# Layers 2 and 3 in one block each on shared transposed tiles; causal mask added on VectorE, scores handled in pairs

## The edit

In the causal stage the mask becomes a float tile, the second matmul goes, and VectorE adds the mask to the diagonal 128 columns of both heads of a query tile in one operation, then reduces both heads in one. TensorE and VectorE hand over pairs: one signal for each two pieces. Two constants of the order move by one (results of the group before after pieces 1 and 3 instead of 0 and 2, the copy of the results after piece 3 instead of 2).

```diff
-    FIRST, LAST, MOVE, RES = (5, 7), (0, 2), 2, 5
+    FIRST, LAST, MOVE, RES = (5, 7), (1, 3), 3, 5
...
-                pe.wait_ge(maxed, PAIRS * g + n + 1)
-                pe.matmul(score[n % 4][:, 0:width], qT[r][0:USED, h, t * P:(t + 1) * P], kT[r][0:USED, h, 0:width], start=True, stop=True)
-                pe.matmul(score[n % 4][:, t * P:width], ident16[:, :], mask[:, :], start=False, stop=True,
-                          skip_group_check=True).then_inc(scored, 1)
+                if h == 0:
+                    pe.wait_ge(maxed, SETS * g + n // H + 1)
+                mm = pe.matmul(score[n % 4][:, 0:width], qT[r][0:USED, h, t * P:(t + 1) * P], kT[r][0:USED, h, 0:width], start=True, stop=True)
+                if h == H - 1:
+                    mm.then_inc(scored, 1)
...
-            def maximum(g, n):
-                t, h = tile_head(n)
-                dve.wait_ge(scored, PAIRS * g + n + 1)
-                dve.tensor_reduce(maxima[:, h, t:t + 1], score[n % 4][:, 0:P * (t + 1)], AX.X, ALU.max).then_inc(maxed, 1)
+            over_heads = mask[:, :].rearrange("p (h s) -> p h s", h=1).to_broadcast([P, H, P])
+            def mask_and_maximum(g, m):
+                t, _ = tile_head(H * m)
+                first = 512 * (H * m % 4)
+                scores = room.psum[:, first:first + 512 * H].rearrange("p (h s) -> p h s", h=H)
+                diagonal = scores[:, :, t * P:(t + 1) * P]
+                dve.wait_ge(scored, SETS * g + m + 1)
+                dve.tensor_tensor(diagonal, diagonal, over_heads, ALU.add).then_inc(masked, 1)
+                dve.wait_ge(masked, SETS * g + m + 1)
+                dve.tensor_reduce(maxima[:, :, t], scores[:, :, 0:P * (t + 1)], AX.X, ALU.max).then_inc(maxed, 1)
```

```diff
+    def x_final(dve, b):
+        dve.wait_ge(added, PER * (b + 1) + 1)
+    return x_final, (finished, GROUPS + 1)
...
+        if space_free is not None:
+            sp.wait_ge(*space_free)
         sp.dma_start(raw[:, :, :], weights).then_inc(landed, DMA)
...
-                            with stage_room(k) as room:
-                                woven, weigh = weave_route(k, "rt3", room, xT, dram["router3"], EXPERTS3, 4, weight, straight=True)
-                                made, buffers, _ = stage_norm(k, "n7", xT=xT, joined=room, woven=woven)
+                with stage_room(k) as room:
...
+                    x_final, attended = attend(3, room, xT, queries3)
+                    woven, weigh = weave_route(k, "rt3", room, xT, dram["router3"], EXPERTS3, 4, weight, straight=True, space_free=attended)
+                    made, buffers, _ = stage_norm(k, "n7", xT=xT, joined=room, woven=woven, before=x_final, banks_free=attended)
...
+                              between=route3, scale=..., stream_made=[attended])
```

More of the change, by code:

```diff
@@ L1303, in stage_attend_causal @@
     LOADS, PUTS = 2 * PARTS, H
-    FIRST, LAST, MOVE, RES = (5, 7), (0, 2), 2, 5
+    FIRST, LAST, MOVE, RES = (5, 7), (1, 3), 3, 5
     MASKED = -1e30
     TURNS = 3
+    SETS = PAIRS // H
     with stage_room(k) as room:
@@ L1321, in stage_attend_causal @@
         gap = sb("gap", [P, PAIRS])
-        ident16, mask = sb("ident16", [P, P], BF16), sb("mask", [P, P], BF16)
+        mask = sb("mask", [P, P])
         score, scoreT, res = room.banks[0:4], room.banks[4:4 + TURNS], room.banks[7]
@@ L1366, in _ @@
             pool.memset(split[:, :, :, :].bitcast(F32), 0.0).then_inc(cleared, 1)
-            pool.memset(ident16[:, :], 0.0).then_inc(cleared, 1)
             pool.memset(mask[:, :], 0.0).then_inc(cleared, 1)
-            pool.wait_ge(cleared, 3)
-            pool.affine_select(out=ident16[:, :], in_=ident16[:, :], compare_op=ALU.not_equal, fill=1.0, base=0,
-                               pattern=[[-1, P]], channel_multiplier=1).then_inc(consts, 1)
+            pool.wait_ge(cleared, 2)
             pool.affine_select(out=mask[:, :], in_=mask[:, :], compare_op=ALU.is_ge, fill=MASKED, base=0,
                                pattern=[[-1, P]], channel_multiplier=1).then_inc(consts, 1)
-        CONSTS = 2
+        CONSTS = 1
         @block.sync
@@ L1478, in turn_results @@
                 mm.then_inc(turned_res, 1)
-            pe.wait_ge(consts, CONSTS)
             for g in range(LEAD):
@@ L1575, in _ @@
             for g in range(LEAD):
-                for n in range(PAIRS):
-                    maximum(g, n)
+                for m in range(SETS):
+                    mask_and_maximum(g, m)
                 if g < 2:
@@ L1583, in slot @@
                     split_maxima(s + 2, place + 2)
-                for n in range(PAIRS):
+                for m in range(SETS):
                     if ahead >= LEAD:
-                        maximum(s + LEAD, n)
-                    if n == RES and not is_first(s):
+                        mask_and_maximum(s + LEAD, m)
+                    if m == RES // H and not is_first(s):
                         finish(s - 1)
@@ L1591, in _, with stage_attend_shared @@
             finish(GROUPS - 1)
-def stage_attend_shared(k, nm, ctx_g, q_hi, q_lo, k_hi, k_lo, tops, factor, queries):
+def stage_attend_shared(k, nm, xT, ctx_g, q_hi, q_lo, k_hi, k_lo, tops, factor, queries, room):
     HD, H, PARTS = HEAD2, 4, 3
@@ new lines, in stage_attend_shared, with sb @@
+    ctx, block = room.memory, room.block
+    def sb(name, shape, dt=F32):
+        return k.sb(ctx, f"{nm}_{name}", shape, dt)
+    qT = [sb(f"qT{r}", [P, 2, S], F32R) for r in range(SLOTS)]
+    kT = [sb(f"kT{r}", [P, S], F32R) for r in range(SLOTS)]
+    vals = [sb(f"vals{r}", [P, TB, OW]) for r in range(2)]
+    probs = [sb(f"probs{n}", [P, S]) for n in range(RING)]
+    resT = sb("resT", [P, S])
+    maxima, inv = [sb(f"maxima{r}", [P, H, TB]) for r in range(2)], sb("inv", [P, TB, H])
+    split = sb("split", [P, H, 2, TB], F32R)
@@ new lines, in stage_attend_shared @@
+    across = [sb(f"across{r}", [P, 2 * H * TB]) for r in range(2)]
+    result = sb("result", [P, TB, H * HD])
+    score, scoreT, res = room.banks[0:4], room.banks[4:4 + TURNS], room.banks[7]
+    turn = room.tiles(4 + (RES + 1) % TURNS)
+    landed, put = ([k.sems(ctx, nm, f"{n}{r}")[0] for r in range(SLOTS)] for n in ("landed", "put"))
+    (cleared, consts, spilled, scored, maxed, max_split, max_turned, max_out, scoredT, exped, valued, vals_kept, res_moved, turned_res,
+     inv_made, finished, added) = k.sems(
+        ctx, nm, "cleared consts spilled scored maxed max_split max_turned max_out scoredT exped valued vals_kept res_moved turned_res "
+        "inv_made finished added")
@@ new lines, in head_tile, with half, set_of, turn_of @@
+    def head_tile(n):
+        return n // (PAIRS // 2), 1 - n % 2, n % (PAIRS // 2) // 2
+    def half(par, count):
+        return slice(HALF * par, HALF * par + count)
+    def set_of(n):
+        return sum(first <= n for first, _ in SETS) - 1
+    def turn_of(n):
+        return (n if n <= RES else n + 1) % TURNS
+    @block.vector
+    def _(dve):
+        for r in range(SLOTS):
+            dve.memset(kT[r][:, :].bitcast(F32), -1.0).then_inc(cleared, 1)
+        for r in range(2):
+            dve.memset(vals[r][:, :, :], 0.0).then_inc(consts, 1)
+        dve.wait_ge(consts, 2)
+        for r in range(2):
+            dve.memset(vals[r][:, :, HD:HD + 1], 1.0).then_inc(consts, 1)
@@ new lines, in stage_attend_shared, with _, spill, load @@
+    made, before = queries(room, xT)
+    @block.sync
+    def _(sp):
+        def spill(b):
+            sp.wait_ge(made, before + TB * (b + 1))
+            part = slice(b * S, (b + 1) * S)
+            for dst, src in zip((q_hi, q_lo), xT):
+                sp.dma_start(dst.rearrange("(c p) t -> p c t", p=P)[:, :, part], src[:, :, part].bitcast(F32)).then_inc(spilled, DMA)
+        def load(g):
+            b, n = g // PER, g % PER
+            r, tokens = g % SLOTS, slice(b * S, (b + 1) * S)
+            if n == 0:
+                sp.wait_ge(spilled, 2 * DMA * (b + 1))
+            for par in range(2):
+                for i, src in enumerate((q_hi, q_lo, q_hi)):
+                    at = HALF * par + HD * i
+                    rows = src[n * H * HD:(n + 1) * H * HD, tokens].rearrange("(jj par d) t -> par d jj t", jj=2, par=2)
+                    sp.dma_start(qT[r][at:at + HD, :, :].bitcast(F32), rows[par]).then_inc(landed[r], DMA)
+                for i, src in enumerate((k_hi, k_hi, k_lo)):
+                    at = HALF * par + HD * i
+                    sp.dma_start(kT[r][at:at + HD, :].bitcast(F32), src[n * HD:(n + 1) * HD, tokens]).then_inc(landed[r], DMA)
+        def send_max(g):
+            sp.wait_ge(max_turned, g + 1)
+            sp.dma_start(tops[g % 4, :, :], across[g % 2][:, :]).then_inc(max_out, DMA)
+        def put_max(g):
+            r = g % SLOTS
+            sp.wait_ge(max_out, DMA * (g + 1))
+            rows = tops[g % 4, :, :].rearrange("(b h o t) i -> h o t b i", b=TB, h=H, o=2)
+            for jj in range(2):
+                for par in range(2):
```

(240 more changed lines are left out.)

306 lines of the change are left out of this document (4 added, 302 removed).

## The computation

```python
# layer 1: causal, 16 heads of 32
scores = jnp.einsum('bhqd,bhkd->bhqk', qh, kh) * inv_sqrt_d
scores = jnp.where(causal, scores, jnp.finfo(scores.dtype).min)
attn = jax.nn.softmax(scores, axis=-1)
out = jnp.einsum('bhqk,bhkd->bhqd', attn, vh)
...
# layers 2 and 3: 32 query heads on 8 key/value heads of 16, no mask; k = v = ctx_512
scores = jnp.einsum('bkgsd,bktd->bkgst', qh, kh) / scale
weights = jax.nn.softmax(scores, axis=-1)
out = jnp.einsum('bkgst,bktd->bkgsd', weights, vh)
...
x = x + _L2_xattn_ref(_layernorm(x, axis=-1), ctx_512, ctx_512)
x = x + _L2_ffn_ref(_layernorm(x, axis=-1), ...)      # routed experts, top 2 of 8, and a shared one
x = x + _L3_xattn_ref(_layernorm(x, axis=-1), ctx_512, ctx_512)
x = x + _L3_ffn_ref(_layernorm(x, axis=-1), ...)      # 8 experts, top 4
```

## Baseline

| | |
|---|---|
| time, median of 3 (range) | 3641.54 us (3637.69 to 3655.68) |
| profiled execution, its own time | 3655.66 us |
| its span | 3653.9 us, granted TensorE clock 0.913 |
| busy, whole span | PE 84%, DVE 61%, ACT 48%, POOL 15% |
| causal stage, 700 to 930 us, busy of 230.00 us | PE 227.22, PEld 126.97, DVE 145.64, ACT 108.30, POOL 97.99 |
| same stretch | granted clock 0.93, DMA share 0.58 |
| causal maxima (L1551) | 256 reductions, 699.1 to 928.7 us; idle before them for the mask matmul (L1447) 38.7 us |
| last work of the two shared attentions' output (L1841) | 2000.5 and 3233.7 us |

### Profiler output for the unedited kernel

How to read it: one execution, slowest core, us unless ns; L and a number is a source line. 1 busy time by engine, 2 the same in 40 slices (tenths; PEclk the granted TensorE clock), 3 DMA queues, 4 the chain that set the end, 5 groups by cost and what they waited for, 6 DMA issues and landing times. The chain is left out here.

```text
span 3653.9 us, 54942 instructions
## 1 busy us (share of the span) xinstructions
PE 3081.5 (84%) x15744; PEld 2113.5 (58%) x15744; DVE 2217.6 (61%) x3833; ACT 1749.4 (48%) x3082; POOL 546.9 (15%) x1150
## 2 busy tenths in 40 slices
PE   4379997899843999658997789999897899979998
PEld 2167886655632888523332577888786333338886
DVE  5876445566352333479995534666556999836555
ACT  5652223345322555337776433566433577754343
POOL 2320000044403000131111310222111011100000
PEclk8699998799976999859999899999998799979999
DMA  4444445865513333343220432666543322103323
GB/s 149 157 135 147 139 140 189 274 158 142 196 58 124 104 108 109 104 120 100 80 61 24 153 136 86 223 242 234 191 146 107 109 79 63 37 21 98 96 93 115
DMA packets 240799, 460.91 MB, mean 126 GB/s; under 512 B 57412, under 2 KB 73924, under 8 KB 240114
## 3 DMA queue, kind: packets, MB, share of 16 engines
q1 hardware_dynamic: 207314, 342.59, 30.3%
q0 software_dynamic: 22480, 96.23, 7.7%
q10 hardware_dynamic: 10864, 20.45, 1.5%
HBM read 342.73 MB, written 113.77 MB: 125 GB/s over the span
## 5 line engine op out<-in xcount | busy, mean ns | idle before, releaser
L1827 DVE TENSOR_REDUCE at_maxima<-psum 128x1 f32<-128x512 f32 (+1 forms) x768 | 620.8, 861 | 36.5 <-PE psum L1735 30.8
L1808 ACT ACTIVATE at_probs<-psum 128x512 f32<-128x512 f32 x1024 | 528.9, 604 | 209.5 <-PE psum L1751 209.5
L1751 PE MATMUL psum<-at_qT,at_kT 50*128 50x512 f32 x1024 | 375.8, 456 | 71.9 <-ACT at_probs L1808 54.2
L1735 PE MATMUL psum<-at_kT,at_qT 48*128 48x512 f32 x1024 | 387.2, 483 | 12.3 <-DVE at_maxima L1827 9.3
L1751 PEld LDWEIGHTS psum<-at_qT,at_kT 50*128 50x128 f32 x1024 | 170.1, 189 | 364.6 <-ACT at_probs L1808 241.8
L1764 PE MATMUL psum<-at_probs,at_vals 128*32 128x512 f32 x2048 | 281.1, 622 | 0.0
L728 PE MATMUL psum<-ffn_w_hi,ffn_hid_hi 128*128 128x512 f32 x768 | 270.9, 393 | 2.8 <-ACT ffn_hid_hi L776 2.8
L486 PE MATMUL psum<-ident,n_normed 128*128 128x128 f32 x512 | 99.1, 360 | 192.7 <-ACT n_normed L449 128.6
L587 ACT ACTIVATE ffn_w_hi<-ffn_w_raw 128x512 fp32r<-128x512 f32 x262 | 161.8, 633 | 157.6 <-PE psum L733 101.1
L595 DVE TENSOR_TENSOR ffn_w_lo<-ffn_w_raw,ffn_w_hi 128x512 fp32r<-128x512 f32 x262 | 176.8, 687 | 77.5 <-ACT ffn_w_hi L587 76.3
L733 PE MATMUL psum<-ffn_w_hi,ffn_hid_lo 128*128 128x512 f32 x768 | 207.1, 391 | 6.7 <-DVE ffn_hid_lo L834 6.7
(11 more groups left out here) (402 smaller groups left out, 7017.1 us busy)
## 6 DMA issues: line engine op xcount, KB each, us to landing
ffn_w_raw<-in_stream SPq DMA_DIRECT2D x262, 256.0 KB, 2.6
ffn_w_hi<-quantized SPq DMA_DIRECT2D x66, 512.0 KB, 3.5
ffn_w_hi<-quantized SPq DMA_DIRECT2D x65, 256.0 KB, 3.1
at_qT<-q_hi SPq DMA_DIRECT2D x256, 64.0 KB, 2.3
ffn2a_w_raw<-in_shared2a SPq DMA_DIRECT2D x26, 512.0 KB
qz_raw<-in_stream SPq DMA_DIRECT2D x16, 768.0 KB, 4.8
quantized<-qz_quant POOLq DMA_DIRECT2D x16, 768.0 KB, 3.8
gathered<-zeros SPq DMA_DIRECT2D x1, 12288.0 KB
```

Of the source, the lines that this page charges most:

```text
L1735: mm = pe.matmul(score[n % 4][:, :], qT[r][half(par, USED), jj, t * P:(t + 1) * P], kT[r][half(par, USED), :], start=True, stop=True)
L1751: pe.matmul(scoreT[turn_of(n)][:, :], kT[r][half(h % 2, USED + 2), t * P:(t + 1) * P], qT[r][half(h % 2, USED + 2), h // 2, :], start=True ...
L1808: act.activation(probs[n % RING][:, :], scoreT[turn_of(n)][:, :], ACT.Exp, scale=factor).then_inc(exped, 1)
L1827: dve.tensor_reduce(maxima[g % 2][:, h:h + banks, t], scores, AX.X, ALU.max).then_inc(maxed, 1)
```

## Expected

TensorE was taken to bound the causal stage, with VectorE the limit after the change. From 3641.5 us, 11 us for the causal stage and 3 for the joined blocks gave about 3627 us, range 3608 to 3645.

## Timing with the edit

Change in run time: -0.39%.

| | before | after |
|---|---|---|
| median (range), 13 executions each | 3640.71 us (3637.65 to 3660.55) | 3631.75 us (3612.94 to 3641.39) |
| mean of the same executions | 3644.4 us | 3629.8 us |
| ratio to before, 95% interval | | 0.9961 (0.9946 to 0.9977), about 14 us less, 8 to 20 |
| profiled execution, its own time / span | 3655.66 / 3653.9 us | 3631.75 / 3630.0 us |
| granted TensorE clock, whole span | 0.913 | 0.912 |

The medians are 9 us apart and the means 15; the ratio, which uses all executions, stands for 14. The steady group is the distance between the first transposed score matmuls of two groups, the same within some 0.01 us from the fifth group on. The causal stage is some 250 of the 3640 us.

What follows compares the result with a forecast made beforehand.

Steps and rivals of the forecast that it cites:

- joined blocks: Blocks of layers 2 and 3: the engines' meeting, 1.48 us before the first statistic, goes on two layers' path; 3 us.
- 11 us from the causal stage: Causal stage: about 0.35 us of the 1.0 us a group is kept, times 32 groups.
- the price of the mask matmul: TensorE, causal stage: removing each mask matmul saves 0.12 us, about 1.0 us a group for eight.
- the share of it that is kept: Causal stage: of the 1.0 us a group taken from TensorE, about 0.35 is kept.
- The limit after the change: Causal stage: VectorE becomes the limit at 6.7 to 6.9 us a group; TensorE alone would need 6.2.
- 5.65 us of work: VectorE, causal group: 4.55 us, plus 1.7 for four adds, less 0.6 saved by four paired reductions.
- gaps between dependent steps: VectorE, causal group: add to reduction, splitting the maxima and finishing the group leave gaps, allowed 1 us as an estimate.
- saved by each pair: VectorE, causal stage: one 1024-column reduction takes 1.226 us, two of 512 take 1.38; about 0.15 saved on each pair.

## Review

### Why the prediction was right in its total and wrong in its limit

**What made the kernel faster.** TensorE bounded the causal stage, and the change takes 256 mask matmuls from it: the steady group fell from 7.20 to 6.63 us, 0.57, and the stage ended 15 us earlier. With the causal stage's change alone the kernel took 3628.44 us, ratio 0.9951 (0.9932 to 0.9970); with the joined blocks alone 3640.65, ratio 0.9982 (0.9963 to 1.0000), the kernel before beside both 3650.82; with both changes 3631.75 against 3640.71, ratio 0.9961 (0.9946 to 0.9977). The causal stage is the main cause. That the matmul is what counts there shows in the kernel before with nothing but the mask matmul left out: 6.46 us a group, ratio 0.9934 (0.9913 to 0.9955).

**The forecast in short.** It said 3627 us, 11 us from the causal stage and 3 from the blocks; the ratio corresponds to 14 us. The 11 us were right partly by luck: the price of the mask matmul was put too high, the share of it that is kept too low, and the start-up of the stage was left out.

**The price of a mask matmul** was put at 0.12 us, which makes 1.0 us a group. With the mask matmul left out and nothing else touched the group took 6.46 us: 0.74 less, 0.093 each. At the place where the price was read it was right: 384 columns took 0.26 us to the next start behind the mask and 0.17 behind another score matmul, and with the mask's own step of 0.04 that makes 0.13. Three of the eight stand so. The term was too large because four of them stand ahead of a results matmul and cost 0.06 to 0.08 us there, and one stands between matmuls of 128 columns and cost 0.08. That a weight load which the short matmul cannot hide makes up most of this is argued from the size of the steps; no run isolates it. The Trainium skill ("TensorE: Matmul & The Clock Gate", section on LDWEIGHTS) puts a weight load at its columns divided by 1.2 in ns whatever the rows, which makes 107 ns for 128 columns, an estimate from its formula. The 0.09 us that became visible behind the mask agree with it, and so does the record of the mask matmul's own load, 98 ns; the records of the loads of the transposed score matmuls do not, with 190 ns (median).

**The limit after the change** is the step that failed. The forecast said that VectorE would become the limit at 6.7 to 6.9 us a group and eat two thirds of the gain. With the add left out of the changed kernel the group still took 6.63 us, as with it, so VectorE's work does not set it; and with single pieces, no mask and no add, but results one piece later as in the changed kernel, it took 6.63 us too, so TensorE's own order does. The forecast gave VectorE 5.65 us of work and 1 us of gaps between dependent steps. It has 5.9 of work (the adds 0.425 us each as forecast, 1226 ns for a pair of 512 columns against twice 690, but a start of 4.65 where 4.55 was taken) and 0.7 idle, 0.20 of that waiting for TensorE. Its own chain thus takes some 6.4 us and fits; the gaps were half as long as allowed. The Trainium skill ("VectorE: DVE Perf Modes", section on the TRN2 errata) gives 120 cycles at 0.96 GHz ahead of the columns for a PSUM source, an estimate of 125 ns saved by each pair; the trace has 154 ns.

**What kept part of the gain** was not in the forecast: two constants of the order, which were read as a detail. With single pieces and no mask, results one piece later cost 0.17 us a group (6.46 to 6.63), and the timeline puts most of it at a copy of the results that ends just before TensorE wants the bank again; in the changed kernel, too, the copy ends at 804.72 us and the results start at 804.81. But the same constants are what lets the changed kernel run at 6.63: with the old ones put back its group took 7.11 us, TensorE waiting 0.39 us for the maxima and VectorE 0.79 for the scores. That VectorE's waits follow from where the results stand is read from the timeline; that the constants decide is shown.

| steady causal group, us | results after pieces 0 and 2 | after 1 and 3 |
|---|---|---|
| mask matmul, single pieces | 7.20 | not run |
| no mask, single pieces | 6.46 | 6.63 |
| no mask, pairs | not run | 6.63 |
| add on VectorE, pairs | 7.11 | 6.63 |

**The start-up of the stage** was left out. Three groups of scores are made ahead with nothing else to do, and there VectorE does set the pace: from the first score matmul to the first transposed one it took 17.6 us instead of 13.8, and 14.0 with the add left out. Yet these 3.8 us did not reach the steady part: the second group began 27.0 us behind the first score matmul with the change and 27.1 before, and the third 38.5 and 38.7. So the 15 us of the trace are 27 steady intervals of 0.57 us, not 32. What the start-up can cost comes later. With the causal stage's change alone TensorE waited 2.8 us for a transfer ahead of the third group, the clock fell to its lower level for 6.8 us behind it, and the fourth group began 49.4 us behind the first score matmul, where it was 45.1 in the trace of the full change and 45.9 before.

**The joined blocks** were put at 3 us, from layer 3's gap alone (1.48 us of idle VectorE) counted twice. That is the right size by the traces, but for layer 2 by luck. Behind layer 3's attention the rest of the program took 418.9 to 419.0 us in the four traces with joined blocks and 420.3 in the four without, 1.4 less. Layer 2's gap was longer and shrank by 4.1 us (4.5 to 0.4), but its shared feed-forward then took 201.5 to 202.1 us from first to last matmul instead of 199.2 to 199.7 (without the late weight in the one trace of before), so that 1.2 to 2.2 us were left. In it the matmuls on the norm's transposed tile started 234 ns apart with the layer's shared tile and 226 to 232 with the block's own; why is open. The kernel with the blocks alone allows 3 us (its interval is 0 to 13 us).

**Traces and clock agree.** The stage ended 15 us earlier in the trace of the full change and 11 in that of the stage alone, and the blocks gave 3: 14 to 18 us together, where the ratio allows 8 to 20. The two spans, however, differ by 24 us. Of that, 17 were a late weight in one execution of before: a line of layer 2's shared feed-forward took 203.3 us there and 186 to 188 in seven other traces. The attention of layer 3, whose code no edit changes, went from first to last output in 349 to 367 us in eight traces, 8.5 us longer in that of the changed kernel than in that of before. A gain of some 0.5% is read from its stage, not from two spans.

### What to carry to other kernels

Price a short matmul between long ones by the start-to-start distances with and without it, and at each place where it stands: the same matmul cost 0.13 us ahead of a wide score matmul and 0.06 to 0.08 ahead of a results matmul. When work moves to an engine with idle time, add up its chain with the gaps between dependent steps, and then look at where the other engine does its long pieces: the changed kernel's group took 6.63 or 7.11 us by the place of the results alone. Count the lead-in of a pipeline by itself, for there the engine with slack may be the limit, but follow it to the first steady group before it is charged. And when a wait between two stages goes, read the time up to the end of the next stage, not the gap alone: of 4.1 us only 1.2 to 2.2 were left.

### What the runs showed of the hardware that was not expected

The steady group repeats to about 0.01 us over some 26 groups, in eight traces (7.20, 7.11, 6.63, 6.46), so differences of 0.1 us a group show in one execution, though the kernel's time spreads by 20 us and more. The same kind of block end cost 4.5 us at one place and 1.9 at another; why layer 2's is longer was not tried. And the matmuls of layer 2's shared feed-forward that read the norm's transposed tile ran at steps of 234 ns in every trace with the joined block's tile and of 226 to 232 ns in every trace with the block's own, 22.3 against 22.0 us for 96 matmuls of the feed-forward: the shared tile and not the execution goes with the slower steps, and what in it does was not tried.
